# Deformable sampling beside attention: gathers limited two groups back, fewer sampling pieces in a projection, other load orders

## The diff under test

Five edits. (1) A group's gathers wait until all nine of the group two back have landed, instead of the first seven of the group one back; one semaphore a group instead of two. (2) A projection has 25 sampling pieces beside it instead of 33, and they are dealt over its six steps instead of over eight parts, so that none is left behind the last step. (3) In an attention stage the pieces stop growing five slots before its end. (4) An attention stage loads the first key differences and queries first, then the keys, then the other key differences. (5) In the first stage the input is loaded ahead of the weights of the offset taps, the taps are copied by ACT instead of DVE, the fill of the expert buffer waits for the input, and PE's wait for the diagonals comes after the statistics.

By the piece numbers in the code, the projections that start with pieces of their own are (0,2), with 47 of them before and 59 after, and (1,2), with none before and 25 after; the tables stage of image 1 has 151 before and 163 after.

```diff
-PROJECT_PIECES = 33
+LAST_SLOTS = 5
+PROJECT_PIECES = 25
-EARLY = 7
...
@@ prepare_weights: block functions become parts called from stage_maps
-        dve.wait_ge(zeroed, 1)
+        act.wait_ge(zeroed, 1)
         for tap in range(TAPS):
-            dve.wait_ge(made, tap + 1)
-            dve.tensor_copy(offset_w.taps[0:CQ, tap, :], banks[tap % 2][0:CQ, 0:OFFS]).then_inc(copied, 1)
+            act.wait_ge(made, tap + 1)
+            act.activation(offset_w.taps[0:CQ, tap, :], banks[tap % 2][0:CQ, 0:OFFS], ACT.Copy).then_inc(copied, 1)
...
+    def clear(pool, maps_in):
         pool.memset(offset_w.taps[:, :, :], 0.0).then_inc(zeroed, 1)
         pool.memset(zeros[:, :], 0.0).then_inc(blank, 1)
         pool.wait_ge(blank, 1)
+        pool.wait_ge(maps_in, 16 * CH)
         for i in range(FILLS):
             pool.dma_start(s["buf"].rearrange("(i p r) n -> i p (r n)", i=FILLS, p=P)[i], zeros[:, :]).then_inc(blanked, 16)
+        pool.wait_ge(blanked, 16 * FILLS)
...
@@ stage_maps, sync: behind the loads of xt, w, wb, dw, dwb, grp, ident
+            load_taps(sp)
+            store_taps(sp)
@@ stage_maps, gpsimd: behind the clearing of pad, outq, outkv
-            end_of_weights(pool)
+            clear(pool, xt_in)
@@ stage_maps, tensor
+            multiply_taps(pe)
             pe.wait_ge(wts, 80)
-            pe.wait_ge(diag_made, MT * TAPS)
...
                 pe.wait_ge(xn_ready, b + 1)
+                pe.wait_ge(diag_made, MT * TAPS)
@@ stage_maps, scalar
+            copy_taps(act)
             act.wait_ge(wts, 80)
@@ Sampling.gather
-        if G * n + g > 0:
-            before = G * n + g - 1
-            pool.wait_ge(self.gathered[before % G], 16 * EARLY * (before // G + 1))
+        if G * n + g > 1:
+            before = G * n + g - 2
+            pool.wait_ge(self.gathered[before % G], 16 * K * (before // G + 1))
         for k in range(K):
             pool.indirect_dma_start(
...
-            ).then_inc(self.gathered[g] if k < EARLY else self.gathered_late[g], 16)
+            ).then_inc(self.gathered[g], 16)
@@ Sampling.q_times_k
-        dve.wait_ge(self.gathered[g], 16 * EARLY * (n + 1))
-        dve.wait_ge(self.gathered_late[g], 16 * (K - EARLY) * (n + 1))
+        dve.wait_ge(self.gathered[g], 16 * K * (n + 1))
@@ stage_project
         def pieces(j):
-            return begin + (upto - begin) * (j + 1) // (STEPS + 2)
+            return begin + (upto - begin) * min(j + 1, STEPS) // STEPS
@@ Attention.first_loads
-        for n in range(min(self.QR, len(self.runs))):
+        self.load_kd(sp, 0, 0)
+        self.load_q(sp, 0)
+        self.load_k(sp, 0)
+        for g in range(1, self.c + 1):
+            self.load_kd(sp, 0, g)
+        for n in range(1, min(self.QR, len(self.runs))):
             if n < self.KR:
                 self.load_k(sp, n)
-            if n == 0:
-                for g in range(self.c + 1):
-                    self.load_kd(sp, 0, g)
             self.load_q(sp, n)
@@ stage_attention
         def pieces(slot):
+            slot = min(slot, at.slots - LAST_SLOTS)
             return begin + (4 * (min(slot, 0) + at.lead) + 7 * max(slot, 0)) * Sampling.PIECES // (7 * TILE_SLOTS)
```

More of the change, by code:

```diff
@@ L155, in sem, with prepare_weights @@
         return sem
-def prepare_weights(nc, stack, block, d, s, keep):
+def prepare_weights(nc, stack, d, s, keep):
     r = Room(nc, stack, "w")
@@ L168, in prepare_weights, with load, store @@
     blank, blanked, taps_out = r.sem("blank"), r.sem("blanked"), r.sem("taps_out")
-    @block.sync
-    def _(sp):
+    def load(sp):
         sp.dma_start(pconv[:, :, :, :], d["pconv"]).then_inc(loaded, 16)
         sp.dma_start(offset_w.off_w[:, :, :], d["off_wT"].rearrange("(h p) n -> p h n", p=P)).then_inc(loaded, 16)
+    def store(sp):
         sp.wait_ge(copied, TAPS + 1)
@@ L176, in _ @@
         sp.wait_ge(taps_out, 16)
-    @block.gpsimd
-    def _(pool):
+    def clear(pool, maps_in):
         pool.memset(offset_w.taps[:, :, :], 0.0).then_inc(zeroed, 1)
@@ L183, in _, with multiply @@
         pool.wait_ge(blank, 1)
+        pool.wait_ge(maps_in, 16 * CH)
         for i in range(FILLS):
             pool.dma_start(s["buf"].rearrange("(i p r) n -> i p (r n)", i=FILLS, p=P)[i], zeros[:, :]).then_inc(blanked, 16)
-    @block.tensor
-    def _(pe):
+        pool.wait_ge(blanked, 16 * FILLS)
+    def multiply(pe):
         pe.wait_ge(loaded, 32)
@@ L198, in _, with copy @@
         pe.wait_ge(copied, TAPS)
-    @block.vector
-    def _(dve):
-        dve.wait_ge(zeroed, 1)
+    def copy(act):
+        act.wait_ge(zeroed, 1)
         for tap in range(TAPS):
-            dve.wait_ge(made, tap + 1)
-            dve.tensor_copy(offset_w.taps[0:CQ, tap, :], banks[tap % 2][0:CQ, 0:OFFS]).then_inc(copied, 1)
[L206 to L212, removed]
+            act.wait_ge(made, tap + 1)
+            act.activation(offset_w.taps[0:CQ, tap, :], banks[tap % 2][0:CQ, 0:OFFS], ACT.Copy).then_inc(copied, 1)
+        act.wait_ge(loaded, 32)
+        act.activation(offset_w.taps[CQ:P, TAPS // 2, :], offset_w.off_w[CQ:P, 0, :], ACT.Copy).then_inc(copied, 1)
+    return banks, load, store, clear, multiply, copy
 def stage_maps(nc, d, s, keep):
@@ L248, in stage_maps @@
         block = stack.enter_context(nc.Block())
-        ps_d, end_of_weights = prepare_weights(nc, stack, block, d, s, keep)
+        ps_d, load_taps, store_taps, clear, multiply_taps, copy_taps = prepare_weights(nc, stack, d, s, keep)
         Q_COPIES = (3, 1)
@@ L650, in __init__ @@
         self.gathered = [r.sem(f"gathered{g}") for g in range(G)]
-        self.gathered_late = [r.sem(f"gathered_late{g}") for g in range(G)]
         self.values_made = r.sem("values_made")
```

## What the kernel has to compute

```python
# layer 0: deformable neighbourhood attention, 8 groups of 32 channels, 9 samples each
qkv = dwconv3x3(gn(x) @ qkv_w + qkv_b, dw_w) + dw_b
off[g] = einsum(pconv(q, off_pconv_w[g]), off_w[g]) + off_b[g] + base[g]   # offsets from a 3x3 conv of q
mask   = einsum(pconv(q, mask_pconv_w), mask_w) + mask_b
k, v   = bilinear samples of k_map, v_map at base grid + off, times mask  # 4 corners x 9 samples x 8 groups
out    = softmax(q . k * HC**-0.5) @ v            # over the 9 samples of a pixel
x      = x + out @ proj_w + proj_b
# layer 1: attention over all 4096 tokens of an image, 8 heads of 32, q/k/v from a 3-tap conv over tokens
t = t + (ln(t) + conv1d(softmax(q @ k.T / sqrt(32)) @ v, Wo) + bo)
# layer 2: top-1 of 8 experts, 256 -> 1024 -> 256
t = t + moe(ln(t))
```

## Where the time went without the edit

| | before |
|---|---|
| median of three runs | 9654.48 us |
| profiled execution, and its span | 9661.05 us, 9659.3 us |
| PE busy | 7723.3 us (80%) |
| DVE busy | 5174.7 us (54%) |
| ACT busy | 3769.2 us (39%) |
| GpSimd busy | 5074.4 us (53%), of it gathers 4816.1 us in 4608 issues of 1045 ns |
| first and last gather issued at | 518.3 us, 7123.5 us |
| DVE on a sampling slot (L769, L775, L821) | 512 of each, 1355, 1349 and 1354 ns |
| a gather from issue to landing | median 3.1 us, at most 13.9 us |
| mean DMA rate | 133 GB/s |

### Its profile

The page is one execution under the profiler, slowest core; times in us unless marked ns, Lnnn a source line. Parts: engine busy times, 40 slices in busy tenths (PEclk is TensorE's granted clock), DMA queues, the critical chain, the costliest instruction groups (busy, mean ns, idle before and its releaser), DMA issues. The chain is left out here.

```text
span 9659.3 us, 96652 instructions
## 1 busy us (share of the span) xinstructions
PE 7723.3 (80%) x31522; PEld 4164.9 (43%) x31522; DVE 5174.7 (54%) x10029; ACT 3769.2 (39%) x5495; POOL 5074.4 (53%) x4864
## 2 busy tenths in 40 slices
PE   7637767645894799879998977997999799989699
PEld 3623333433442344434444433443444344435466
DVE  6543335555664566656666555665653466634233
ACT  2101103201462266525665533662666155541232
POOL 1067777667777777767777777776730000001322
PEclk9868888867897799979999988998999799999899
DMA  3844335666543545454444366445430311115221
GB/s 129 296 147 136 121 121 177 222 210 207 162 141 109 175 139 147 125 176 129 143 135 143 117 176 181 142 129 174 141 101 27 93 46 46 40 45 154 84 73 55
DMA packets 658547, 1283.59 MB, mean 133 GB/s; under 512 B 189044, under 2 KB 398219, under 8 KB 643409
## 3 DMA queue, kind: packets, MB, share of 16 engines
q0 software_dynamic: 234240, 639.57, 22.1%
q1 hardware_dynamic: 405392, 562.58, 19.6%
q10 hardware_dynamic: 18432, 75.51, 2.0%
HBM read 1003.44 MB, written 278.91 MB: 133 GB/s over the span
## 5 line engine op out<-in xcount | busy, mean ns | idle before, releaser
L727 POOL DMA_INDIRECT sa_slot<-s_table,sa_rec x4608 | 4816.1, 1045 | 2274.5 <-issue 1384.1
L1704 DVE CUSTOM_DVE_ANT_0 a_above<-a_late,a_above 128x512 f32<-128x512 f32 x1600 | 1101.5, 688 | 1434.7 <-PE a_late L1556 1320.8
L1636 ACT ACTIVATE a_p<-a_s 128x1024 f32<-128x1024 f32 x1600 | 1628.1, 1020 | 126.8 <-PE a_s L1594 124.9
L1611 PE MATMUL a_ctx<-a_p,a_v 128*64 128x512 f32 x6400 | 1574.5, 613 | 83.2 <-issue 82.6
L1645 ACT ACTIVATE a_above<-a_diff 128x512 f32<-128x512 f32 x1600 | 957.8, 599 | 1657.3 <-PE a_diff L1544 1387.5
L769 DVE TENSOR_TENSOR sa_slot<-sa_slot,sa_q 128x1152 f32<-128x1152 f32 x512 | 693.9, 1355 | 1013.3 <-DMA sa_slot<-s_table,sa_rec 996.9
L1594 PE MATMUL a_s<-a_q,a_k 98*128 98x512 f32 x3200 | 1049.3, 412 | 3.9 <-ACT a_p L1636 3.9
L878 PE MATMUL sa_sums<-keep_ident,sa_vals 128*128 128x128 f32 x4608 | 680.1, 297 | 420.1 <-DVE sa_vals L821 420.1
L1556 PE MATMUL a_late<-a_k,a_q 96*128 96x512 f32 x1600 | 816.4, 510 | 174.7 <-DVE a_pair_max L1704 173.2
L1544 PE MATMUL a_diff<-a_kd,a_q 96*128 96x512 f32 x1600 | 724.9, 453 | 195.2 <-DMA a_q<-s_q 156.1
L878 PEld LDWEIGHTS sa_sums<-keep_ident,sa_vals 128*128 128x128 f32 x4608 | 608.8, 155 | 518.0 <-DVE sa_vals L821 438.8
(11 more groups left out here) (280 smaller groups left out, 8077.1 us busy)
## 6 DMA issues: line engine op xcount, KB each, us to landing
sa_slot<-s_table,sa_rec POOLq DMA_INDIRECT x4608, 3.1
s_table<-t_rows ACTq DMA_DIRECT2D x64, 1024.0 KB, 7.6
a_q<-s_q SPq DMA_DIRECT2D x480, 128.0 KB, 3.5
s_part<-a_o SPq DMA_DIRECT2D x160, 256.0 KB, 2.5
t_qwin<-s_dwq SPq DMA_DIRECT2D x64, 512.0 KB, 6.7
t_kvwin<-s_dwkv SPq DMA_DIRECT2D x64, 386.0 KB, 10.4
a_kd<-s_kd SPq DMA_DIRECT2D x384, 64.0 KB, 3.5
a_o<-s_part SPq DMA_DIRECT2D x96, 256.0 KB, 3.5
```

The costliest lines, as they stand in the source:

```text
L727: pool.indirect_dma_start(out=self.slot[g][:, k, :, :, :].rearrange("p c a n -> p (c a n)"), out_offset=None, in_=self.s["table"][n // TIL ...
L1611: mm = pe.matmul(self.ps_ctx[i * 2 * HD:(i + 1) * 2 * HD, :], self.v_and_ones(run.head, kb), self.p[slot % P_SLOTS][:, i * CHUNK:(i + 1) * ...
L1636: act.activation(self.p[slot % P_SLOTS][:, :], self.ps_s[slot % 2], ACT.Exp, scale=float(HD) ** -0.5).then_inc(self.exped, 1)
L1704: dve.tensor_tensor_reduce(above, self.ps_late, above, 1.0, LOWEST, ALU.add, ALU.max, self.pair_max[:, t, j:j + 1]).then_inc(self.late_got, 1)
```

## On the chip

Run time went down by 2.0%.

The changed kernel takes 9465.0 us (median of eight runs, 9457.2 to 9478.6) against 9659.7 us before (median of eight too; the 9654.48 us ahead of the prediction are the median of three of them): a ratio of 0.980, 95% interval 0.9789 to 0.9811, 195 us off. The profiled execution took 9463.31 us, with a span of 9461.5 us.

A forecast was written before the change was run, and what follows sets the result against it. Gathers were taken to bound the kernel until the third attention block, then PE, with gathers just keeping pace. 9654 - 90 - 70 + 50 - 25 - 10 - 15 gave 9494, raised for overlap to 9520 us, range 9425 to 9625.

The forecast's parts named there:

- Gathers, 90 us on the path: Ahead of the third block's projection: waiting two groups back removes most of GpSimd's 383 us wait; about 150 us, taken as 90.
- Projections, 70 us off in five of them: Five projections not bound by gathers: the eight pieces after the last step go, about 11 us each, 70 us off.
- The stretch ahead of projection (1,2), 50 us back: Block (1,2) needs 1,722 pieces, comes with 1,697; 25 run with PE idle, costing 35 to 80 us, taken as 50.
- The 12 more pieces ahead of (0,2), forecast as free: Ahead of block (0,2): 12 more pieces lie inside the gather-bound stretch, so no time was added for them.
- The 10 us forecast for the last slots: Ends of the attention stages: the last slots without pieces take 10 us off.
- Head 15 us: First stage: the input load no longer waits for the taps' store; first product near 67 instead of 82 us, 15 off.
- stage starts 25 us: Seven attention starts, where PE waits 156 us for first queries: queries come earlier, 3 to 4 us each, 25 us off.
- the allowance for overlap: Whole kernel: some of the summed gains will overlap, so 9494 us was raised to a forecast of 9520 us.

## Review

### Why the prediction's time held, and which steps were wrong

The main cause of the 195 us is that a group of nine gathers no longer waits for the first seven of the group right before it, but for all nine of the one before that. With this one edit on the kernel before, it took 9453.6 instead of 9661.8 us, 208 us less; with all the rest of the change and the old wait, only 25 us less. The time came out inside the stated range by luck: the largest term was less than half of what it should have been, and terms too hopeful by 86 us hid most of that.

In what follows, (b,c) is the block c of 1024 queries of image b. A piece is one thirtieth of the sampling of a tile of 128 pixels, whose eight groups of gathers go into eight slots. The tables stage makes the table of rows of image 1, with sampling beside it.

**Gathers, 90 us on the path: wrong size, 208 us, and the wrong place.** The prediction said that only the wait ahead of block (0,2)'s projection counts, since in attention PE is busy for 92 us of 100 and the gathers "just keep pace". They did not. In attention stage (0,3), GpSimd issued 890 gathers in 1281 us, a group in 12.95 us, and VectorE used up 98.4 groups, one in 13.02 us. That the two rates agree proves nothing yet, since with eight slots the one can never get far from the other. What tells is who waited. GpSimd never waited for a free slot before the change. VectorE took up its groups with 2.9 others issued ahead in the stage's first 400 us and 1.3 in its last 280 us, and all 63 us of its waits for gathers lay in the last 476 us. The lead at the start hid the slower side. VectorE's program has the pieces and the attention's maxima in one order, so such a wait also holds the maxima, and PE's next products behind them. With the wait two groups back and no other edit, the lead stayed at 3.7 to 2.7 groups, GpSimd did wait for free slots, and the same stage took 1241 us; stage (0,2) took 888 instead of 927 us. A PE that is 92% busy was read as the limit. With the wait made longer, for all nine of the group before, attention (0,3) took 234 us more with the same PE instructions, and the kernel 1213 us more for 1299 us of longer waits on GpSimd.

What the old wait cost came from the slow landings, not from the usual ones. Where the trace tells the landing of a gather (1,088 of 4,608), it came a median of 3.1 us after the start of its issue, but over 5.1 us after it for one in ten, and 13.9 us at most. Two gathers stood between the seventh, which had to have landed, and the next group; seventh and two more take 3 x 1.26 = 3.8 us to issue, more than the median landing. So 293 of 511 groups began with about the usual 0.3 us of idle time, and 75 that lost over 2 us made up 310 of the 388 us lost ahead of groups. With the whole group before in between, even the slowest landings were mostly covered: 15 groups lost over 2 us, and those to slots that were not free.

The Trainium skill ("DMA: Bandwidth & Descriptors", the section on the anatomy of one DMA on the GpSimd path) puts a fixed cost of about 2.0 us of setup and completion on every such transfer, whatever its size; the median of 3.1 us here is longer, and no run here divides it into its parts. The Trainium skill's page "Perfetto Trace Analysis" (the part on a GpSimd-issued DMA's instruction) says that the profiled span ends with the descriptors and not with the data. The trace agrees: 1.05 us of span against 3.1 us to landing.

**Projections, 70 us off in five of them: wrong, about 24 us.** The forecast was that with the eight pieces behind a projection's last step gone, 11 us and more of each go. The pieces did go, but the tail did not empty. VectorE's last own result of projection (0,3) and its first operation of the attention stage, before and then after:

```profile
4281.39 1.28 DVE L1293 SCALAR_TENSOR_TENSOR p_lo<-p_c,p_wb,p_hi 128x1024 fp32r<-128x1024 f32 x1 [4.93 <-ACT p_hi L1253]
...
4294.69 3.47 DVE L1694 MEMSET a_k<- 2x4096 f32 x1 [1.22 <-issue]
```

```profile
4118.12 1.28 DVE L1292 SCALAR_TENSOR_TENSOR p_lo<-p_c,p_wb,p_hi 128x1024 fp32r<-128x1024 f32 x1 [4.76 <-ACT p_hi L1252]
...
4125.47 3.47 DVE L1695 MEMSET a_k<- 2x4096 f32 x1 [6.07 <-issue]
```

Before, VectorE was at pieces until 1 us before the stage's end, and its last own result came 12.0 us before it. After, that result still comes 6.1 us before the end: the last queries are stored at 4119.8 us, and the next stage's first load goes out at 4124.5 us. So about 6 of the 11 us went at most; the projections (0,0), (0,1), (0,3) shortened by 3 to 5 us and (1,1) by 14, and (1,0) did not.

**The stretch ahead of projection (1,2), 50 us back: right.** The forecast was that too few pieces arrive there, so that the rest runs with PE idle. That stretch took 56 us with PE busy for 15 of them, and the stage grew by 48 us. The number of pieces was slightly off: by the code 1,695 arrive where 1,722 are needed, so 27 run there and not 25.

**The 12 more pieces ahead of (0,2), forecast as free: wrong.** They were to vanish in a part of the kernel that waits for gathers anyway. Beside the new wait, the edits on the pieces lengthen the tables stage by 24 us and projection (0,2) by 18 us. GpSimd's rate is only kept if there is a free slot: with fewer pieces beside the projections and the stages' ends, it waited 239 us for free slots in the whole run instead of 117 us with the gathers' edit alone. Ahead of projection (0,2) these waits are about 50 us (the longest 11 us near 1572 us, 20 us near 1769 us and 6 us near 2378 us) instead of 10 us; those gathers were missing in the stretches that wait for gathers. That this idle time is the whole cause is argued from the waits, not isolated.

Together the smaller projections and empty last slots were worth nothing beside the old wait (9655.5 against 9661.8 us, ratio 0.9988, 0.9973 to 1.0002) and cost 48 us beside the new one: with them taken back, and all else of the change kept, the kernel took 9417.3 us. The 10 us forecast for the last slots was not measured by itself, nor was the cost of either edit. By the piece numbers in the code, the empty last slots alone would still bring 1,727 pieces to projection (1,2), enough, and the smaller projections alone 1,711, eleven too few; it takes both to leave 27.

**Head 15 us, stage starts 25 us: too much, 19 to 32 us together.** The first product starts 17 us earlier, about as forecast, but the maps of image 1 only 9 to 11 us. At the attention stages' starts the queries come 12 us earlier in (0,3), but the keys that the next product needs only 3.4 us, and 11.6 us in all seven; both load orders together took 19 us off the kernel before.

So the time fell inside the range because errors went opposite ways. The gathers were forecast 118 us too small. The pieces were forecast as 30 us off (70 and 10 off, 50 back) and cost 48 us beside the new wait, 78 us too good; the load orders were forecast as 40 us off and brought 19 us alone and 32 us beside the new wait (240 - 208). The sum of the terms was 9494 us, and the allowance for overlap that made 9520 us of it moved it away from the 9465 us measured.

### What to carry to other kernels

A producer that runs ahead through a ring of slots hides its own slowness at the start of every stage. Ask who waits for whom, and when: if the producer never waits for a free slot, its lead shrinks over the stage and the consumer's waits pile up at the end, then the producer is the limit, however busy the main engine looks. Equal mean rates do not show it, since the ring forces them. Before limiting small transfers by an earlier one, look at their slowest landings and not only at the median, and let the limit lie far enough back that the slow ones have landed too. And after such a limit falls, time the other parts of the change again: a split of work that was free beside the old limit may cost time beside the new one.

### What the runs showed of the hardware

The gathers' rate has a ceiling of its own in this kernel. In the stretches where it hardly waited, GpSimd issued 76 or 77 gathers in 100 us, with a median issue of 0.95 us and a steady 0.31 us between two. The mean issue of 1.05 us is longer since some take up to 8.3 us. The mean idle time ahead of a group's first gather was 1.0 us in attention (0,1) to (0,3) and 2.2 us in the tables stage, where the DMA engines moved 226 GB/s:

```profile
1804.00:2333.00 529.00, 237.74 (x1573) 225.88 (x1571) 297.28 (x529) 51.44 (x116) 352.85 (x345) 0.70 0.68 226
```

With nine of nine to wait for it was 3.3 and 4.6 us, and two groups back, without the other edits, 0.3 to 0.7 and 0.6 us. The two more gathers to wait for are 2.5 us of issue (2 x 1.26), and 2.2 to 2.4 us of that were lost.
